# A gated network on TensorE: products with high halves ahead of those with low halves, the gate ahead of the other factor, banks waited for one by one

## The chip, the cores and the metric

The kernel runs on all 8 cores of one Trainium2 chip. Each core works on one batch element of 1024 tokens with 128 features, and nothing passes between the cores. The metric is the device time in microseconds of the slowest core. The median of the runs shown is 187.75 us (187.74 to 187.82, three runs).

## What is computed

An encoder of four layers with linear attention works on the layer-normalised input; its output is layer-normalised and added to the input. After that comes the part which the change touches, a network of five matrix products with ternary weights:

```
h = silu(x @ w1.T * s1) * (x @ w2.T * s2)   # 128 -> 512, gate and up
h = gelu(h @ h1.T * sh1)                    # 512 -> 512
h = gelu(h @ h2.T * sh2)                    # 512 -> 512
y = h @ w3.T * s3                           # 512 -> 128
x = x + layernorm(y)                        # x was layer-normalised on the way in
```

## The kernel before, in words

**Staging.** Features lie on the partitions, tokens along the free side. The 1024 tokens are two tiles `t` of 512 (`NT`) and four segments `s` of 256; the 512 hidden features are four blocks `m` of 128 (`KB`). Every product of the network has 128 x 128 weights and 128 x 512 moving values and fills one of the eight PSUM banks.

**High and low halves.** TensorE takes fp32r operands. So that nothing is lost, each activation is split into a high half (rounded to fp32r) and a low half (the rest), and each product is made with both. `exact` (L907 to 912) issues them: high at L909, low at L912. A third product with a low half of the weights (L911) is in the code for weights that fp32r does not hold; the program reads a flag and branches around it. With these inputs the branch `exact_network` runs, so `lo` is None and each product is two matmuls with the same weights, high and then low.

**Where the halves come from.** For the gated products ScalarE copies the transposed tokens into `hhi` (`act_xhi`, L899) and VectorE subtracts to get `hlo` (`dve_xlo`, L904). For the first hidden layer ScalarE makes Silu of the gate (L941), VectorE the product with the other factor (`dve_gate`, L948), ScalarE the high half `ahi` (L955), and GpSimd or VectorE the low half `alo` (L960). For the second hidden layer and the output ScalarE applies Gelu twice, first in full into `g32` (L998), then rounded into the high half (L999), and VectorE subtracts (L1012).

**Order.** Each engine runs one queue in the order written out in the block at the end of the file; semaphores join the engines. TensorE's order is `pe_network`: the transposes of segments 0 and 1, the final product of segment 3, the gated products of tile 0 (`pe_gated`), the first three k of its first hidden layer (`pe_hidden1`), the transposes of segments 2 and 3 (`pe_xnt`, L893), the fourth k, mixed with the gated products of tile 1, its first hidden layer, then the second hidden layers (`pe_hidden2_first`, `pe_hidden2`) and the output (`pe_down`, `pe_out_tokens`). A wait in that queue holds everything behind it.

**Waits before the change.** The gated products wait once for `xlo_done`. ScalarE's Silu waits for `gu_mm`, which counts pairs of gate and up. `pe_hidden1` waits for `gr_done` (the gate products that read the banks it will overwrite) once for all of its blocks, and `pe_hidden` waits before each `k` for the low half. The tokens of segments 2 and 3 take their inverse root from GpSimd (`pool_rsqrt`, L778 and L780) and are normalised by VectorE (`dve_xn`, L877).

Of the kernel before, what the change touches and what calls it, by code (L numbers as in the profile page):

```python
# [11 lines left out]
ACT = mybir.ActivationFunctionType  # L12
# [3 lines left out]
CORES, T, D, H, L, HID = 8, 1024, 128, 16, 4, 512  # L16
P = 128
# [4 lines left out]
SPT = NT // SEG  # L22
# [3 lines left out]
KB = HID // P  # L26
# [10 lines left out]
OG, OU, OH1, OH2, OD = 0, HID, 2 * HID, 2 * HID + KB * HID, 2 * HID + 2 * KB * HID  # L37
# [4 lines left out]
VS1, VB1, VS2, VB2, VBO, VB2F, VSF, VBF, VG, VU, VH1, VH2 = 0, 4, 8, 12, 16, 20, 24, 25, 26, 30, 34, 38  # L42
# [21 lines left out]
def after(engine, sem, count):  # L64

    if count > 0:
        engine.wait_ge(sem, count)


def encoder_ffn(nc, x, consts, embed, wpack, vecs, brow, fpack, out):  # L70
    with ExitStack() as ctx:
        def sb(name, shape, dt=F32, to=ctx):
            return to.enter_context(nc.sbuf_tensor(name, shape, dt))

        def sem(name):
            return ctx.enter_context(nc.semaphore(name))
# [12 lines left out]
        hhi, hlo = sb("hhi", [P, T], F32R), sb("hlo", [P, T], F32R)  # L89
# [4 lines left out]
        ahi, alo = sb("ahi", [P, KB, T], F32R), sb("alo", [P, KB, T], F32R)  # L94
# [21 lines left out]
        ghi, glo = sb("ghi", [P, KB, T], F32R), sb("glo", [P, KB, T], F32R)  # L116
        g32 = sb("g32", [P, 4, NT])
# [41 lines left out]
        gu_mm, sg_done, gr_done, grhi_done, grlo_done = *sems("gu_mm sg_done gr_done"), *(  # L159
            [sem(f"{n}{m}") for m in range(KB)] for n in ("grhi_done", "grlo_done"))  # L160
        h1_mm, g1_done, g1lo_done, h2_mm, g2_done, g2lo_done = sems("h1_mm g1_done g1lo_done h2_mm g2_done g2lo_done")
# [579 lines left out]

        FIN, XNT = (1, 2, 6, 7), (5, 0, 6, 7)
        S = 2 * L

        def sc(a, s):
# [156 lines left out]
            dve.tensor_tensor(hlo[:, seg(s)], xnt(s), hhi[:, seg(s)], ALU.subtract).then_inc(xlo_done, 1)  # L904


        def exact(pe, out_ap, lo, w, xh, xl, start, stop):  # L907

            pe.matmul(out_ap, fhi[:, w], xh, start=start, stop=False)  # L909
            if lo is not None:  # L910
                pe.matmul(out_ap, lo[:, w], xh, start=False, stop=False)  # L911
            return pe.matmul(out_ap, fhi[:, w], xl, start=False, stop=stop)  # L912

        def gu_bank(t, m):

            return 2 * m if t == 0 else 4 + 2 * (m % 2)

        def pe_gated(t, lo, blocks):
            pe = nc.tensor
            for m in blocks:  # L920
                n = KB * t + m
                if m == 0:
                    pe.wait_ge(xlo_done, SPT * (t + 1))
                if t == 0 and m == 3:

                    pe.wait_ge(u_done, SEGS)
                if t == 1:

                    pe.wait_ge(gr_done, n - 1)
                for k, w0 in ((0, OG), (1, OU)):  # L930
                    w = slice(w0 + m * P, w0 + (m + 1) * P)
                    last = exact(pe, bank(gu_bank(t, m) + k), lo, w, hhi[:, tile(t)], hlo[:, tile(t)], True, True)
                last.then_inc(gu_mm, 1)

        def act_gated(t, blocks):
            act = nc.scalar
            for m in blocks:
                n = KB * t + m
# [23 lines left out]
        def pe_hidden(t, lo, w0, hi, low, lo_done, done, ks, blocks):  # L962

            pe = nc.tensor
            for k in ks:
                pe.wait_ge(*lo_done(k))
                for m in blocks:
                    w = slice(w0 + k * HID + m * P, w0 + k * HID + (m + 1) * P)
                    last = exact(pe, bank(4 * t + m), lo, w, hi[:, k, tile(t)], low[:, k, tile(t)], k == 0, k == KB - 1)
                    if k == KB - 1:  # L970
                        last.then_inc(done, 1)

        def pe_hidden1(t, lo, ks, blocks=range(KB)):

            nc.tensor.wait_ge(gr_done, 2 if t == 0 else KB + 3 + blocks[-1] // 2)
            pe_hidden(t, lo, OH1, ahi, alo, lambda k: (grlo_done[k], t + 1), h1_mm, ks, blocks)

        def pe_hidden2(t, lo, blocks):

            for m in blocks:  # L980
                pe_hidden(t, lo, OH2, ghi, glo, lambda k: (g1lo_done, KB * t + k + 1), h2_mm, range(KB), range(m, m + 1))

        def pe_hidden2_first(lo):

            for r in range(KB):
                pe_hidden(0, lo, OH2, ghi, glo, lambda k: (g1lo_done, r + 1), h2_mm, range(r, r + 1), range(r))
                pe_hidden(0, lo, OH2, ghi, glo, lambda k: (g1lo_done, r + 1), h2_mm, range(r + 1), range(r, r + 1))

        def act_hidden(t, vs, mm, hi, done, slot_free, blocks=range(KB)):

            act = nc.scalar
            for m in blocks:
                n = KB * t + m
                act.wait_ge(mm, n + 1)

                act.wait_ge(*slot_free(n))
                scale = vec[:, vs + m:vs + m + 1]
                act.activation(g32[:, n % 4, :], bank(4 * t + m), ACT.Gelu, scale=scale)  # L998
                act.activation(hi[:, m, tile(t)], bank(4 * t + m), ACT.Gelu, scale=scale).then_inc(done, 1)  # L999

        def act_hidden1(t):
            act_hidden(t, VH1, h1_mm, ghi, g1_done, lambda n: (grlo_done[n], 2) if n < KB else (g1lo_done, n - KB + 1))

        def act_hidden2(t, blocks):
            act_hidden(t, VH2, h2_mm, ahi, g2_done, lambda n: (g1lo_done, KB + n + 1) if n < KB else (g2lo_done, n - KB + 1), blocks)

        def dve_hidden_lo(t, hi, low, ready, done, blocks=range(KB)):
            dve = nc.vector
# [46 lines left out]
        def pe_network(lo):  # L1055
            pe_xnt(0)
            pe_warm_up(KEEP_WARM // 4)
            pe_xnt(1)
            pe_final(3)
            pe_gated(0, lo, range(KB))  # L1060
            pe_hidden1(0, lo, range(KB - 1))
            pe_xnt(2)
            pe_xnt(3)
            pe_hidden1(0, lo, range(KB - 1, KB), range(2))
            pe_gated(1, lo, range(2))

# [12 lines left out]
            pe_down(1, lo)  # L1079
            pe_out_tokens(2)  # L1080
            pe_out_tokens(3)
# [496 lines left out]
```

## Time and profile before

| | us |
|---|---|
| median of the runs | 187.75 |
| the profiled execution, in all | 186.56 |
| span of its slowest core (7) | 184.8 |
| spans of the cores | 183.1 to 184.8 |
| TensorE busy on core 7 | 171.2 |
| VectorE, ScalarE, GpSimd busy on core 7 | 140.6, 128.3, 74.5 |

The network takes the span from about 128 us on. A span runs from the first to the last instruction of a core; what lies around it is in the time of the execution. "PE" in the rows is TensorE's matmul, "PEld" its weight load, DVE is VectorE, ACT ScalarE, POOL GpSimd. Matmuls overlap: the duration of one, about 0.39 us for 512 columns, is longer than the step from one start to the next, about 0.23 us, and a pause is read from the idle time in brackets or from the starts.

### The profile page before, as it was taken

How to read it: one execution, taken by the hardware profiler on the slowest of the kernel's cores; microseconds unless marked ns; L12 is line 12 of the kernel's file. 1: busy time of each engine (PE TensorE's matmuls, PEld its weight loads, DVE VectorE, ACT ScalarE, POOL GpSimd, SP SyncE). 2: the span in 40 equal slices, each digit the busy share in tenths (PEclk: the TensorE clock that was granted, in tenths of full speed). 3: DMA queues.
4: the chain of work that ended last, by engine and by line, in shares of the span. 5: the costliest groups of instructions: out<-in, count | busy, mean ns of one | idle time of the engine just before them, and what ended most of it. 6: DMA issues, size and time to landing. Idle time of an engine off the chain costs nothing.

```text
span 184.8 us, 3107 instructions; the slowest of 8 cores (183.1 to 184.8 us)
## 1 busy us (share of the span) xinstructions
PE 171.2 (93%) x970; PEld 143.4 (78%) x970; DVE 140.6 (76%) x357; ACT 128.3 (69%) x324; POOL 74.5 (40%) x100
## 2 busy tenths in 40 slices
PE   7789999999999999999999999997989889999970
PEld 7668878879978778978889868997857668888840
DVE  6875976996886998987889876986688483555354
ACT  2456676867976856976887876859580489998461
POOL 2373347374567373486456537101566020000020
PEclk9999999999999999999999999999699999999999
DMA  3899714000023000000000000000000000000011
GB/s 104 225 310 329 260 26 151 4 0 0 2 49 125 2 0 0 5 0 0 0 0 4 2 0 0 4 0 5 0 0 0 0 0 4 0 2 0 0 56 58
DMA packets 2904, 7.97 MB, mean 43 GB/s; under 512 B 452, under 2 KB 1220, under 8 KB 2760
## 3 DMA queue, kind: packets, MB, share of 16 engines
q1 hardware_dynamic: 2744, 7.75, 13.8%
q8 instruction: 8, 0.13, 0.3%
q14 instruction: 8, 0.07, 0.1%
q10 hardware_dynamic: 144, 0.02, 0.1%
HBM read 7.25 MB, written 0.52 MB: 42 GB/s over the span
## 4 chain that ended last, share of the span: by engine, by line
PE 68%; DVE 16%; ACT 9%; DMA 3%; issue 2%; POOL 0%; DVEq 0%; ACTq 0%
PE bank L909 9%; PE bank L592 9%; PE bank L912 8%; DVE alo L392 5%; PE bank L648 4%; PE bank L676 4%; PE bank L580 3%; PE bank L657 3%; PE bank L698 3%; PE bank L699 3%; DMA vec<-vecs 3%; PE bank L621 2%; PE bank L623 2%; PE bank L622 2%; PE bank L615 2%
## 5 line engine op out<-in xcount | busy, mean ns | idle before, releaser
L340 POOL TENSOR_TENSOR hlo<-hf,hhi 127x256 fp32r<-127x256 f32 x28 | 20.5, 740 | 14.5 <-DVE hf L333 13.7
L528 POOL TENSOR_TENSOR wlo<-wall,whi 128x512 fp32r<-128x512 f32 (+1 forms) x12 | 14.3, 1191 | 18.1 <-ACT whi L438 18.1
L459 ACT ACTIVATE bank<-bank 128x256 f32<-128x256 f32 x32 | 11.7, 365 | 12.2 <-PE bank L592 11.9
L323 DVE TENSOR_TENSOR hhi<-xc,bank 127x256 fp32r<-127x256 f32 x32 | 13.4, 418 | 8.6 <-ACT bank L464 8.3
L592 PE MATMUL bank<-sq,ones 128*128 128x256 f32 x64 | 19.0, 399 | 1.0 <-ACT sq L453 0.8
L392 DVE SCALAR_TENSOR_TENSOR alo<-bank,ahi 128x512 fp32r<-128x512 f32 x32 | 19.6, 677 | 0.0
L501 ACT ACTIVATE ahi<-bank 128x512 fp32r<-128x512 f32 x32 | 16.5, 603 | 3.6 <-PE bank L707 3.6
L909 PE MATMUL bank<-ahi,fhi 128*128 128x512 f32 x40 | 16.0, 401 | 2.4 <-POOL alo L960 0.9
L621 PE MATMUL bank<-ahi,whi 128*128 128x256 f32 (+1 forms) x52 | 16.9, 326 | 0.4 <-DVE alo L392 0.4
L698 PE MATMUL bank<-hhi,whi 128*128 128x256 f32 x64 | 17.2, 305 | 0.1
L453 ACT ACTIVATE sq<-xc 128x256 f32<-128x256 f32 x27 | 10.9, 413 | 9.0 <-DVE xc L398 5.4
L622 PE MATMUL bank<-ahi,wlo 128*128 128x256 f32 (+1 forms) x52 | 15.9, 305 | 0.0
L623 PE MATMUL bank<-alo,whi 128*128 128x256 f32 (+1 forms) x52 | 15.9, 305 | 0.0
L699 PE MATMUL bank<-hhi,wlo 128*128 128x256 f32 x64 | 15.7, 281 | 0.0
L912 PE MATMUL bank<-alo,fhi 128*128 128x512 f32 x40 | 15.6, 391 | 0.0
L515 POOL TENSOR_TENSOR sq<-xc 128x256 f32<-128x256 f32 x9 | 5.5, 612 | 20.9 <-DVE xc L398 9.0
L544 POOL TENSOR_TENSOR flo<-fw,fhi 128x512 fp32r<-128x512 f32 x11 | 13.8, 1277 | 0.0
L998 ACT ACTIVATE g<-bank,vec 128x512 f32<-128x512 f32 x16 | 11.5, 718 | 3.3 <-PE bank L912 3.2
L592 PEld LDWEIGHTS bank<-sq,ones 128*128 128x128 f32 x64 | 10.2, 189 | 4.6 <-ACT sq L453 3.2
L698 PEld LDWEIGHTS bank<-hhi,whi 128*128 128x128 f32 x64 | 12.1, 189 | 1.5 <-DVE hf L333 0.8
L909 PE MATMUL bank<-ghi,fhi 128*128 128x512 f32 x32 | 12.6, 395 | 0.0
L912 PE MATMUL bank<-glo,fhi 128*128 128x512 f32 x32 | 12.6, 392 | 0.0
(164 smaller groups left out, 496.7 us busy)
## 6 DMA issues: line engine op xcount, KB each, us to landing
fw<-fpack SPq DMA_DIRECT2D x1, 2816.0 KB, 16.0
wall<-wpack SPq DMA_DIRECT2D x3, 448.0 KB, 4.4
wall<-wpack SPq DMA_DIRECT2D x4, 320.0 KB, 6.9
xt<-x SPq DMA_DIRECT2D x2, 256.0 KB, 4.7
emb<-embed SPq DMA_DIRECT2D x2, 256.0 KB, 5.4
out<-ob SPq DMA_DIRECT2D x4, 128.0 KB, 1.8
wall<-wpack SPq DMA_DIRECT2D x1, 256.0 KB, 8.5
wall<-wpack SPq DMA_DIRECT2D x1, 192.0 KB, 4.5
```

The lines of the kernel that those rows point to most:

```text
L340: engine.tensor_tensor(feats(hlo)[:, seg(s)], product, feats(hhi)[:, seg(s)], ALU.subtract).then_inc(lo_done[s], 1)
L392: dve.scalar_tensor_tensor(alo[:, m, tile(t)], bank(4 * t + m), 0.0, ahi[:, m, tile(t)], ALU.max, ALU.subtract).then_inc(rlo_done, 1)
L501: act.activation(ahi[:, m, tile(t)], bank(4 * t + m), ACT.Relu).then_inc(rhi_done, 1)
L528: pool.tensor_tensor(wlo[:, l % 2, cols], wall[:, l % 2, cols], whi[:, l % 2, cols], ALU.subtract).then_inc(done, 1)
L592: pe.matmul(rstd(j, s), ones[:, :], sq[:, seg(s)], start=True, stop=True).then_inc(var_done, 1)
L621: pe.matmul(out_ap, lhi, rhi, start=start, stop=False)
L622: pe.matmul(out_ap, llo, rhi, start=False, stop=False)
L623: return pe.matmul(out_ap, lhi, rlo, start=False, stop=stop)
L698: pe.matmul(o, whi[:, l % 2, w1_cols(m)], hhi[:, seg(s)], start=s % SPT == 0, stop=False)
L699: pe.matmul(o, wlo[:, l % 2, w1_cols(m)], hhi[:, seg(s)], start=False, stop=False)
L909: pe.matmul(out_ap, fhi[:, w], xh, start=start, stop=False)
L912: return pe.matmul(out_ap, fhi[:, w], xl, start=False, stop=stop)
```

## The change

- `exact` is parted into `exact_hi` and `exact_lo`.
- `pe_gated` waits for `xhi_done` first. In block 0 it issues gate high, up high, then waits for `xlo_done`, then gate low, up low. In the other blocks it issues gate high, gate low, up high, up low. Gate low raises a semaphore of its own, `gate_mm`, for which Silu now waits; VectorE's gate product waits for `gu_mm` as well.
- The transposed tokens of segment 1 go to bank 4, no longer bank 0, since bank 0 is now written before `xlo` has read them.
- `pe_hidden` waits for the high half of a `k`, issues the high products of all its blocks, waits for the low half and issues the low products. In the last `k` each block has its high and low product one behind the other, with the wait for the low half ahead of the first low product.
- The banks of the first hidden layer are waited for one by one (`free`): even banks for Silu, odd ones for the gate product. In tile 1 the first two `k` are issued block by block.
- Gelu is written first to the high half (with a semaphore of its own) and then in full. The low half still waits for both.
- `pe_down` waits for the high half, issues the high product, waits for the low half, issues the low product.

```diff
-        FIN, XNT = (1, 2, 6, 7), (5, 0, 6, 7)
+        FIN, XNT = (1, 2, 6, 7), (5, 4, 6, 7)
...
                 if m == 0:
-                    pe.wait_ge(xlo_done, SPT * (t + 1))
+                    pe.wait_ge(xhi_done, SPT * (t + 1))
...
-                for k, w0 in ((0, OG), (1, OU)):
-                    w = slice(w0 + m * P, w0 + (m + 1) * P)
-                    last = exact(pe, bank(gu_bank(t, m) + k), lo, w, hhi[:, tile(t)], hlo[:, tile(t)], True, True)
-                last.then_inc(gu_mm, 1)
+                gate, up = bank(gu_bank(t, m)), bank(gu_bank(t, m) + 1)
+                wg, wu = slice(OG + m * P, OG + (m + 1) * P), slice(OU + m * P, OU + (m + 1) * P)
+                exact_hi(pe, gate, lo, wg, hhi[:, tile(t)], True)
+                if m == 0:
+                    exact_hi(pe, up, lo, wu, hhi[:, tile(t)], True)
+                    pe.wait_ge(xlo_done, SPT * (t + 1))
+                exact_lo(pe, gate, wg, hlo[:, tile(t)], True).then_inc(gate_mm, 1)
+                if m > 0:
+                    exact_hi(pe, up, lo, wu, hhi[:, tile(t)], True)
+                exact_lo(pe, up, wu, hlo[:, tile(t)], True).then_inc(gu_mm, 1)
...
-                act.wait_ge(gu_mm, n + 1)
+                act.wait_ge(gate_mm, n + 1)
...
             dve.wait_ge(sg_done, n + 1)
+            dve.wait_ge(gu_mm, n + 1)
...
             for k in ks:
-                pe.wait_ge(*lo_done(k))
-                for m in blocks:
-                    w = slice(w0 + k * HID + m * P, w0 + k * HID + (m + 1) * P)
-                    last = exact(pe, bank(4 * t + m), lo, w, hi[:, k, tile(t)], low[:, k, tile(t)], k == 0, k == KB - 1)
-                    if k == KB - 1:
-                        last.then_inc(done, 1)
+                pe.wait_ge(*hi_done(k))
+                if k < KB - 1:
+                    for m in blocks:
+                        if k == 0 and free is not None:
+                            pe.wait_ge(*free(m))
+                        exact_hi(pe, bank(4 * t + m), lo, cols(k, m), hi[:, k, tile(t)], k == 0)
+                    pe.wait_ge(*lo_done(k))
+                    for m in blocks:
+                        exact_lo(pe, bank(4 * t + m), cols(k, m), low[:, k, tile(t)], False)
+                else:
+                    for n, m in enumerate(blocks):
+                        exact_hi(pe, bank(4 * t + m), lo, cols(k, m), hi[:, k, tile(t)], False)
+                        if n == 0:
+                            pe.wait_ge(*lo_done(k))
+                        exact_lo(pe, bank(4 * t + m), cols(k, m), low[:, k, tile(t)], True).then_inc(done, 1)
...
-            nc.tensor.wait_ge(gr_done, 2 if t == 0 else KB + 3 + blocks[-1] // 2)
+            def free(m):
+                return (gr_done if m % 2 else sg_done, KB * t + 2 * t + m // 2 + 1)
...
-                act.activation(g32[:, n % 4, :], bank(4 * t + m), ACT.Gelu, scale=scale)
-                act.activation(hi[:, m, tile(t)], bank(4 * t + m), ACT.Gelu, scale=scale).then_inc(done, 1)
+                act.activation(hi[:, m, tile(t)], bank(4 * t + m), ACT.Gelu, scale=scale).then_inc(hi_done, 1)
+                act.activation(g32[:, n % 4, :], bank(4 * t + m), ACT.Gelu, scale=scale).then_inc(done, 1)
...
             for k in range(KB):
+                w = slice(OD + k * D, OD + (k + 1) * D)
+                pe.wait_ge(g2hi_done, KB * t + k + 1)
+                if k == 0:
+                    pe.wait_ge(g2_done, KB * t + 1)
+                exact_hi(pe, bank(4 * t), lo, w, ahi[:, k, tile(t)], k == 0)
                 pe.wait_ge(g2lo_done, KB * t + k + 1)
-                w = slice(OD + k * D, OD + (k + 1) * D)
-                last = exact(pe, bank(4 * t), lo, w, ahi[:, k, tile(t)], alo[:, k, tile(t)], k == 0, k == KB - 1)
+                last = exact_lo(pe, bank(4 * t), w, alo[:, k, tile(t)], k == KB - 1)
...
-            pe_hidden1(1, lo, range(2), range(2))
-            pe_hidden1(1, lo, range(2), range(2, KB))
+            for m in range(KB):
+                pe_hidden1(1, lo, range(2), range(m, m + 1))
```

## Rows read from the trace of the kernel before

**Rows 1.** Page of core 7: busy us (share of the span), instructions
```profile
PE 171.2 (93%) x970; PEld 143.4 (78%) x970; DVE 140.6 (76%) x357; ACT 128.3 (69%) x324; POOL 74.5 (40%) x100
```

**Rows 2.** Chain that ended last, core 7: start us, us, engine, tile, line
```profile
142.31 0.70 POOL rx L780
143.03 0.61 DVE xn L877 x2
...
149.99 0.76 DVE g L948
...
177.13 0.70 DVE alo L1012
```

**Rows 3.** Timeline of TensorE, core 0: start us, us, operation [idle before <-releaser]
```profile
135.49 0.47 PE L909 MATMUL bank<-ahi,fhi 128*128 128x512 f32 x1 [0.90 <-POOL alo L960]
...
142.01 0.44 PE L893 MATMUL bank<-eye,xn 128*128 128x128 f32 x2 [0.60 <-DVE xn L877]
...
142.98 0.40 PE L912 MATMUL bank<-alo,fhi 128*128 128x512 f32 x1
143.38 0.50 PE L909 MATMUL bank<-hhi,fhi 128*128 128x512 f32 x1
...
147.91 0.40 PE L912 MATMUL bank<-hlo,fhi 128*128 128x512 f32 x1
149.11 0.50 PE L909 MATMUL bank<-ahi,fhi 128*128 128x512 f32 x1 [0.80 <-DVE g L948]
149.44 0.39 PE L912 MATMUL bank<-alo,fhi 128*128 128x512 f32 x1
...
156.50 0.40 PE L909 MATMUL bank<-ghi,fhi 128*128 128x512 f32 x1
...
167.50 0.40 PE L909 MATMUL bank<-ahi,fhi 128*128 128x512 f32 x1
...
176.19 0.50 PE L909 MATMUL bank<-ahi,fhi 128*128 128x512 f32 x1 [0.69 <-DVE alo L1012]
176.52 0.40 PE L912 MATMUL bank<-alo,fhi 128*128 128x512 f32 x1
```

**Rows 4.** Stretch, core 7: us, busy PE PEld DVE ACT POOL, PEclk, DMA, GB/s
```profile
132.00:136.00 4.00, 4.00 (x16) 3.06 (x14) 2.44 (x8) 2.23 (x4) 1.51 (x4) 0.80 0.00 0
```

**Rows 5.** Timeline of TensorE, core 7, first transposes and gated products
```profile
128.50 0.41 PE L893 MATMUL bank<-eye,xn 128*128 128x128 f32 x2 [1.12 <-DVE xn L877]
...
132.25 0.63 PE L909 MATMUL bank<-hhi,fhi 128*128 128x512 f32 x1
132.68 0.63 PE L912 MATMUL bank<-hlo,fhi 128*128 128x512 f32 x1
```

**Rows 6.** Cores: span and mean granted clock
```profile
core 3: 184.4 us, clock 0.997
...
core 7: 184.8 us, clock 0.991
```

**Rows 7.** Timeline of VectorE, core 0
```profile
132.55 0.75 DVE L948 SCALAR_TENSOR_TENSOR g<-bank,vec,sg 128x512 f32<-128x512 f32 x1
...
142.90 0.42 DVE L904 TENSOR_TENSOR hlo<-bank,hhi 128x256 fp32r<-128x256 f32 x1 [0.61 <-ACT hhi L899]
...
148.30 1.52 DVE L948 SCALAR_TENSOR_TENSOR g<-bank,vec,sg 128x512 f32<-128x512 f32 x2 [0.68 <-ACT sg L941]
```

**Rows 8.** Timeline of VectorE, core 7, first gate product
```profile
134.06 0.75 DVE L948 SCALAR_TENSOR_TENSOR g<-bank,vec,sg 128x512 f32<-128x512 f32 x1 [1.06 <-ACT sg L941]
```

**Rows 9.** Timeline of ScalarE, core 0
```profile
144.62 0.69 ACT L941 ACTIVATE sg<-bank,vec 128x512 f32<-128x512 f32 x1 [1.75 <-PE bank L912]
...
150.50 1.28 ACT L1279 ACT_TABLE_LOAD   x1
```

**Rows 10.** Timeline of GpSimd, core 0
```profile
147.77 1.28 POOL L960 TENSOR_TENSOR alo<-g,ahi 128x512 fp32r<-128x512 f32 x1 [6.45 <-ACT ahi L955]
```

**Rows 11.** Waits, core 7: engine, line, waited for, us in total, times, longest
```profile
ACT g L998 <- PE bank L912: 3.2, 3, 1.5
```

More of the change, by code:

```diff
@@ L158, in encoder_ffn @@
         xn_done, xnt_mm, xhi_done, xlo_done = sems("xn_done xnt_mm xhi_done xlo_done")
-        gu_mm, sg_done, gr_done, grhi_done, grlo_done = *sems("gu_mm sg_done gr_done"), *(
+        gate_mm, gu_mm, sg_done, gr_done, grhi_done, grlo_done = *sems("gate_mm gu_mm sg_done gr_done"), *(
             [sem(f"{n}{m}") for m in range(KB)] for n in ("grhi_done", "grlo_done"))
-        h1_mm, g1_done, g1lo_done, h2_mm, g2_done, g2lo_done = sems("h1_mm g1_done g1lo_done h2_mm g2_done g2lo_done")
+        h1_mm, g1hi_done, g1_done, g1lo_done = sems("h1_mm g1hi_done g1_done g1lo_done")
+        h2_mm, g2hi_done, g2_done, g2lo_done = sems("h2_mm g2hi_done g2_done g2lo_done")
         y_mm, yf_done, yt_mm, yst_done, yag_done, vy_done, lny_done, ry_done, ob_done, stored = sems(
@@ L904, in dve_xlo, with exact_hi @@
             dve.tensor_tensor(hlo[:, seg(s)], xnt(s), hhi[:, seg(s)], ALU.subtract).then_inc(xlo_done, 1)
-        def exact(pe, out_ap, lo, w, xh, xl, start, stop):
+        def exact_hi(pe, out_ap, lo, w, xh, start):
             pe.matmul(out_ap, fhi[:, w], xh, start=start, stop=False)
@@ L911, in exact, with exact_lo @@
                 pe.matmul(out_ap, lo[:, w], xh, start=False, stop=False)
+        def exact_lo(pe, out_ap, w, xl, stop):
             return pe.matmul(out_ap, fhi[:, w], xl, start=False, stop=stop)
+        def exact(pe, out_ap, lo, w, xh, xl, start, stop):
+            exact_hi(pe, out_ap, lo, w, xh, start)
+            return exact_lo(pe, out_ap, w, xl, stop)
         def gu_bank(t, m):
@@ L960, in gate_lo, with pe_hidden, cols @@
             engine.tensor_tensor(alo[:, m, tile(t)], g32[:, n % 4, :], ahi[:, m, tile(t)], ALU.subtract).then_inc(grlo_done[m], 1)
-        def pe_hidden(t, lo, w0, hi, low, lo_done, done, ks, blocks):
+        def pe_hidden(t, lo, w0, hi, low, hi_done, lo_done, done, ks, blocks, free=None):
             pe = nc.tensor
+            def cols(k, m):
+                return slice(w0 + k * HID + m * P, w0 + k * HID + (m + 1) * P)
             for k in ks:
-                pe.wait_ge(*lo_done(k))
-                for m in blocks:
-                    w = slice(w0 + k * HID + m * P, w0 + k * HID + (m + 1) * P)
-                    last = exact(pe, bank(4 * t + m), lo, w, hi[:, k, tile(t)], low[:, k, tile(t)], k == 0, k == KB - 1)
-                    if k == KB - 1:
-                        last.then_inc(done, 1)
+                pe.wait_ge(*hi_done(k))
[13 more added lines that the diff above has]
+                        exact_lo(pe, bank(4 * t + m), cols(k, m), low[:, k, tile(t)], True).then_inc(done, 1)
@@ L973, in pe_hidden1 @@
         def pe_hidden1(t, lo, ks, blocks=range(KB)):
-            nc.tensor.wait_ge(gr_done, 2 if t == 0 else KB + 3 + blocks[-1] // 2)
-            pe_hidden(t, lo, OH1, ahi, alo, lambda k: (grlo_done[k], t + 1), h1_mm, ks, blocks)
+            def free(m):
+                return (gr_done if m % 2 else sg_done, KB * t + 2 * t + m // 2 + 1)
+            pe_hidden(t, lo, OH1, ahi, alo, lambda k: (grhi_done[k], t + 1), lambda k: (grlo_done[k], t + 1), h1_mm, ks, blocks, free)
         def pe_hidden2(t, lo, blocks):
@@ L980, in pe_hidden2 @@
             for m in blocks:
-                pe_hidden(t, lo, OH2, ghi, glo, lambda k: (g1lo_done, KB * t + k + 1), h2_mm, range(KB), range(m, m + 1))
+                pe_hidden(t, lo, OH2, ghi, glo, lambda k: (g1hi_done, KB * t + k + 1), lambda k: (g1lo_done, KB * t + k + 1), h2_mm,
+                          range(KB), range(m, m + 1), lambda m: (g1_done, KB * t + m + 1))
         def pe_hidden2_first(lo):
             for r in range(KB):
-                pe_hidden(0, lo, OH2, ghi, glo, lambda k: (g1lo_done, r + 1), h2_mm, range(r, r + 1), range(r))
@@ L987, in pe_hidden2_first @@
-                pe_hidden(0, lo, OH2, ghi, glo, lambda k: (g1lo_done, r + 1), h2_mm, range(r + 1), range(r, r + 1))
-        def act_hidden(t, vs, mm, hi, done, slot_free, blocks=range(KB)):
+                hi_done, lo_done = (lambda k: (g1hi_done, r + 1)), (lambda k: (g1lo_done, r + 1))
+                pe_hidden(0, lo, OH2, ghi, glo, hi_done, lo_done, h2_mm, range(r, r + 1), range(r))
+                pe_hidden(0, lo, OH2, ghi, glo, hi_done, lo_done, h2_mm, range(r + 1), range(r, r + 1), lambda m: (g1_done, m + 1))
@@ L991, in act_hidden @@
+        def act_hidden(t, vs, mm, hi, hi_done, done, slot_free, blocks=range(KB)):
             act = nc.scalar
@@ L997, in act_hidden @@
                 scale = vec[:, vs + m:vs + m + 1]
-                act.activation(g32[:, n % 4, :], bank(4 * t + m), ACT.Gelu, scale=scale)
-                act.activation(hi[:, m, tile(t)], bank(4 * t + m), ACT.Gelu, scale=scale).then_inc(done, 1)
+                act.activation(hi[:, m, tile(t)], bank(4 * t + m), ACT.Gelu, scale=scale).then_inc(hi_done, 1)
+                act.activation(g32[:, n % 4, :], bank(4 * t + m), ACT.Gelu, scale=scale).then_inc(done, 1)
         def act_hidden1(t):
-            act_hidden(t, VH1, h1_mm, ghi, g1_done, lambda n: (grlo_done[n], 2) if n < KB else (g1lo_done, n - KB + 1))
+            act_hidden(t, VH1, h1_mm, ghi, g1hi_done, g1_done, lambda n: (grlo_done[n], 2) if n < KB else (g1lo_done, n - KB + 1))
         def act_hidden2(t, blocks):
-            act_hidden(t, VH2, h2_mm, ahi, g2_done, lambda n: (g1lo_done, KB + n + 1) if n < KB else (g2lo_done, n - KB + 1), blocks)
+            act_hidden(t, VH2, h2_mm, ahi, g2hi_done, g2_done, lambda n: (g1lo_done, KB + n + 1) if n < KB else (g2lo_done, n - KB + 1), blocks)
         def dve_hidden_lo(t, hi, low, ready, done, blocks=range(KB)):
```

## The prediction

> **What bounds the kernel now.** I read the page first, then the spans of the cores, then the chain that ended last from 128 us on, then each engine's timeline of the network, on core 7 (the slowest) and on core 0 (an undisturbed one). TensorE is busy 93% of the span [rows 1], so a gain can only come from the places where it stands. The chain shows those in the network: it leaves TensorE for the token chain (GpSimd's power, VectorE's normalisation, the transpose), for VectorE's gate product, and for VectorE's last low half [rows 2]. On core 0 they are five pauses [rows 3]: 0.90 us before 135.49, until GpSimd has the low half of block 0; 0.60 before 142.01, until xn of the last segment is there; a short one before 143.38 (the step from 142.98 is 0.40 and not 0.23), until xlo; 0.80 before 149.11, until the gate product; 0.69 before 176.19, until the last low half. After a pause the next step is long as well: 149.11 to 149.44 is 0.33, against a mean of 0.228 from 149.44 to 156.50 (31 steps). From 149.11 to 171 TensorE never stops, and ScalarE and VectorE run beside it.
>
> Core 7 has one thing more: its granted clock is 0.80 in the stretch from 132 to 136 [rows 4], so its first gated products step at 0.43 [rows 5], the 1.2 GHz level. It spans 184.8; core 3, without that, spans 184.4 [rows 6]. The sum is made against this execution: its slowest core spans 184.8, it took 186.56 in all, and the median of the runs is 187.75, 1.19 above. I carry differences over.
>
> **The change part by part.** No matmul, activation or subtraction is added or taken away; only order and waits change. I keep core 0's times.
>
> Gated products, first half. Gate and up start on xhi, at best at the end of the preceding final products, and the gate's Silu starts after 3 matmuls and not 4 (first block) or after 2 and not 4 (the others). So Silu 1 comes 2 steps, 0.46 us, earlier. That buys little here: gate product 0 starts at 132.55 with no idle time before it [rows 7], as VectorE is still at u of segment 3. It ends at 133.30 as before, ScalarE's copy to ahi and GpSimd's low half follow it, and they start as before. On core 7 it is otherwise: there the gate product did wait 1.06 us for Silu [rows 8], because the gated products ran at 0.43; gate first gives back one such step, 0.43 to 0.46, and the whole token chain behind it (gate, low halves, xn, transposes) follows in the order of the VectorE queue.
>
> First hidden layer, first half. The four high products of k=0 (4 x 0.23 = 0.91) fill the 0.90 pause before 135.49. But the next thing in TensorE's order is the transpose of segments 2 and 3, and these wait for xn, which hangs on GpSimd's power [rows 2]. So on core 0 the 0.9 us is spent again as a longer pause at 140.1 to 142.01: the gain is 0. On core 7 it is the 0.45 by which that chain came earlier.
>
> Gated products, second half. xlo of segment 3 is one subtraction behind xhi, from 142.90 to 143.32 [rows 7], so with xhi alone the pause before 143.38 goes: 0.40 - 0.23 = 0.17, and the long step behind it, 0.11. Gate 0 ends one step earlier: Silu of block 4 goes from 144.62 [rows 9] to about 144.1 (0.28 + 0.23), Silu 5 comes 0.28 + 2 x 0.23 = 0.74 earlier, gate product 5 and Silu 6 with it. The gate products of blocks 6 and 7, now 148.30 and about 149.06 [rows 7], become about 147.6 and 148.3.
>
> First hidden layer, second half. TensorE ends the gated products 0.28 earlier, at 147.87 (147.91 + 0.23 - 0.28). It then waits bank by bank: Silu 6 (about 147.55), gate product 6 (148.33), Silu 7 (148.3), gate product 7 (149.07). Block 0's second low product, at 148.56, needs GpSimd's low half of block 1, which was 147.77 + 1.28 [rows 10] and comes 0.74 earlier, 148.3. Each bank is free before its turn (block m comes at 147.87 + 0.91 m), so the pause from 148.15 to 149.11, 0.96, goes with the long step, 0.11. What is late next is ScalarE: the table load of 150.50 [rows 9] comes only 0.74 earlier, while TensorE comes 0.28 + 0.96 + 0.11 = 1.35 earlier. That is covered: ScalarE waited 3.2 us, in three waits, for TensorE in the Gelu stage [rows 11].
>
> Second hidden layer and output. Hi before the full Gelu: the low half still waits for both, so it isn't earlier. The stream was unbroken, so nothing is won until the last block: there the high product no longer stands behind the low half. It cost 176.19 to 176.52, 0.33, then 0.39 for the last; now the last one runs after a pause, 0.50, so 0.33 + 0.39 - 0.50 = 0.22 is saved. The table load of ScalarE behind the last Gelu ends at about the same time, so it is no more.
>
> Waits. By the loops, the executed path gains 71 waits on TensorE: 2 gated, 21 first hidden, 38 second hidden, 10 output. Nearly all are fulfilled when reached. Bounds: the second hidden layer waits ahead of every pair and steps at 11.00/48 = 0.2292, the first hidden one at 0.2277 with few waits inside [rows 3]. That is 0.003 us a wait, 0.2 in all. The other end is that a wait breaks the stream and costs the long step, 0.11. I take 0.2, as those waits are of the same kind; below zero is excluded, as a fulfilled wait frees nothing.
>
> Every matmul has a weight load of its own, 970 and 970 [rows 1], also where high and low with the same weights follow each other, so parting them costs no load. The Trainium skill ("TensorE: Matmul & The Clock Gate", "Step-by-step: what each phase is for") says that loads are separate so that weights can stay for many matmuls; by that a parted pair would pay a second load, at most 88 of them at 143.4/970 = 0.148 us, 13 us if nothing covered them. The trace disagrees, and the sum takes 0. The change also adds 8 increments, behind the gate products; the four increments in the last 8 of the 32 matmuls up to 156.50 leave their step at 0.228 [rows 3]. The same page ("The cost: per-tile semaphore tail") puts 26.3 ns on each increment of packed tiles, which would be an estimated 0.21 us; the rows show none of it, and the sum takes 0.
>
> **Sum.** An undisturbed core: 0.28 + 1.07 + 0.22 - 0.2 = 1.37, rounded 1.4. Core 7: 1.4 + 0.45 = 1.85. So core 7 goes from 184.8 to 182.95 and core 3 from 184.4 to 183.0: the slowest is 1.8 lower. 187.75 - 1.8 = 185.95, and I say 185.9, as not all 71 waits stand on the path. If the slowest core of an unprofiled run is undisturbed it is 186.35; with the waits at nothing on a core like 7 it is 185.7.
>
> **The rivals.**
> A clock fall in the new pause. Between 140.1 and 142.2 TensorE now does four transposes and stands the rest, where it stood 0.60. On core 7 the clock fell behind a pause of 1.12 us and the first four transposes [rows 5]; core 3 had no such fall. If it fell here, 8 to 10 products of 142.2 onward would cost 0.43 and not 0.23, 1.6 to 2.0 us on the stretch that feeds Silu: about 187.6, no change.
> Waits that break the stream: the slower case. Place: second hidden layer and output, where a high and a low wait now stand inside each pair. Price: 0.11 each. It decides from 1.8 / 71 = 0.026 a wait, one broken in four. One in two gives 36 x 0.11 = 4 and 189.9. Against it: the stretch from 156.50 had a wait for every pair and stepped at 0.229.
> Waits at a mild price, 0.006 to 0.02: 0.4 to 1.4 lost, 186.2 to 187.2.
> ScalarE binds: then the Gelu stage gives only 0.74 + 0.22 of it, 186.6. Against it: the 3.2 us [rows 11].
> The change does not do what it says, as the token chain eats the first 0.9: that is in the forecast for undisturbed cores; were the second half's 0.96 eaten too, 187.3.
>
> **How the numbers follow.** The forecast (185.5 to 186.4) 0.68; mild price 0.12; clock 0.09; ScalarE or the eaten second pause 0.06; broken stream 0.05. The range 185.5 to 187.1 takes in the first, the milder waits and ScalarE, some 0.83. Faster and slower count from 0.2% (0.38 us), about what a measurement of this kernel can tell from no change: faster 0.84, same 0.10, slower 0.06.
>
> **What would show it.** Right: no pause of TensorE from 142.2 to the end of the first hidden layer; the pause at 135 gone and that of the transposes about 0.9 longer on undisturbed cores; Silu 4 one step behind the low gate product; the table load before Gelu 0.7 earlier and the start of the second hidden layer 1.3; the last high product ahead of the last low half. Wrong: a step over 0.235 in the second hidden layer; a granted clock under 1 between 140 and 147; a pause that ends on Silu or GpSimd's low half in the second half; ScalarE without idle time in the Gelu stage.

## The result and the profile after

The changed kernel takes 185.56 us (median of six, 185.16 to 185.75), beside 187.59 (median of six, 186.86 to 187.82) for the kernel before. The ratio is 0.9895, with an interval from 0.9874 to 0.9915: 2.0 us less, between 1.6 and 2.4 by the interval. 185.56 lies just above the low end of the range, 185.5. The profiled execution took 185.16; its slowest core spans 183.4 and not 184.8.

The page of core 1, the slowest, answers to [rows 1]:

```profile
span 183.4 us, 3120 instructions; the slowest of 8 cores (181.5 to 183.4 us)
PE 172.0 (94%) x970; PEld 145.4 (79%) x970; DVE 140.7 (77%) x357; ACT 128.6 (70%) x324; POOL 74.4 (41%) x100
```

The work is the same, 970 matmuls with 970 weight loads. The cores answer to [rows 6]:

```profile
core 1: 183.4 us, clock 0.985
...
core 3: 181.5 us, clock 0.992
...
core 6: 181.5 us, clock 0.991
```

Core 1 is the one on which the granted clock fell to half this time. I call this the fall. Its stretches (us; busy PE, PEld, DVE, ACT, POOL; granted clock) answer to [rows 4]:

```profile
130.00:132.00 2.00, 2.00 (x11) 2.00 (x11) 1.23 (x4) 1.40 (x2) 0.73 (x1) 0.52 0.00 0
132.00:136.00 4.00, 4.00 (x16) 3.21 (x16) 3.12 (x11) 2.57 (x5) 1.78 (x4) 0.81 0.00 0
```

Core 6 is undisturbed. Its TensorE timeline answers to [rows 3], that of core 0 before. The cores start the network at different times, so I compare times from the first transpose of the tokens: 128.10 on this core, 128.07 on core 0 before, so that these two can be read side by side.

```profile
128.10 0.41 PE L894 MATMUL bank<-eye,xn 128*128 128x128 f32 x2 [1.12 <-DVE xn L878]
...
134.15 1.08 PE L910 MATMUL bank<-ahi,fhi 128*128 128x512 f32 x4
135.33 1.19 PE L915 MATMUL bank<-alo,fhi 128*128 128x512 f32 x4
136.36 1.08 PE L910 MATMUL bank<-ahi,fhi 128*128 128x512 f32 x4
...
139.09 1.07 PE L915 MATMUL bank<-alo,fhi 128*128 128x512 f32 x4
140.83 0.41 PE L894 MATMUL bank<-eye,xn 128*128 128x128 f32 x2 [0.67 <-DVE xn L878]
141.94 0.44 PE L894 MATMUL bank<-eye,xn 128*128 128x128 f32 x2 [0.70 <-DVE xn L878]
...
142.92 0.39 PE L915 MATMUL bank<-alo,fhi 128*128 128x512 f32 x1
143.14 0.63 PE L910 MATMUL bank<-hhi,fhi 128*128 128x512 f32 x2
...
147.56 0.40 PE L915 MATMUL bank<-hlo,fhi 128*128 128x512 f32 x1
147.79 0.42 PE L910 MATMUL bank<-ahi,fhi 128*128 128x512 f32 x1
...
155.09 0.40 PE L910 MATMUL bank<-ghi,fhi 128*128 128x512 f32 x1
...
166.10 0.40 PE L910 MATMUL bank<-ahi,fhi 128*128 128x512 f32 x1
...
173.93 0.40 PE L910 MATMUL bank<-ahi,fhi 128*128 128x512 f32 x1
...
174.78 0.49 PE L915 MATMUL bank<-alo,fhi 128*128 128x512 f32 x1 [0.46 <-DVE alo L1044]
```

Of the five pauses of before, the one ahead of the first hidden layer is filled by four high products (134.15); only about 0.26 of it is left ahead of their low products (135.33). It has moved to the transposes, which wait twice (0.67 and 0.70), where they waited 0.60 once. The step from 142.92 to 143.14 is 0.22, where it was 0.40. From 147.56 to 147.79 there is no pause; 0.80 stood there, with a long step behind it. The last block still waits, but only its low product does. Between 147.79 and 155.09 lie 32 steps of 0.228, between 155.09 and 166.10 48 of 0.2294: the waits inside the pairs have not lengthened the step.

The other engines of core 6 answer to [rows 7, 9, 10]. VectorE, gate products:

```profile
132.49 1.40 DVE L962 SCALAR_TENSOR_TENSOR g<-bank,vec,sg 128x512 f32<-128x512 f32 x2
...
147.49 1.51 DVE L962 SCALAR_TENSOR_TENSOR g<-bank,vec,sg 128x512 f32<-128x512 f32 x2 [0.59 <-ACT sg L954]
```

GpSimd, low half of block 1:

```profile
146.96 1.30 POOL L974 TENSOR_TENSOR alo<-g,ahi 128x512 fp32r<-128x512 f32 x1 [5.72 <-ACT ahi L969]
```

ScalarE, Silu of blocks 4 and 5 and the table load:

```profile
144.04 1.39 ACT L954 ACTIVATE sg<-bank,vec 128x512 f32<-128x512 f32 x2 [1.25 <-PE bank L915]
149.69 1.28 ACT L1315 ACT_TABLE_LOAD   x1
```

With the 0.03 between the two first transposes taken off, Silu of block 4 is 0.61 earlier (144.62 to 144.04), and the last gate products, the low half of block 1 and the table load are each 0.84 earlier (148.30, 147.77 and 150.50 before).

Up to the output all undisturbed cores agree within 0.05; the end of the span is that of most of them. From the first transpose of the tokens, in us, worked out from the timelines (start of the transposes of segment 3; last start of the gated products; first start of the second hidden layer; last four transposes of the output; end of the span):

| | transposes, segment 3 | gated, last | second hidden | output | end |
|---|---|---|---|---|---|
| before | 13.93 | 19.83 | 28.42 | 49.31 | 55.08 |
| after | 13.85 | 19.46 | 27.00 | 47.65 | 53.37 |
| gain | 0.08 | 0.37 | 1.42 | 1.66 | 1.71 |

These columns are the yardstick for the experiments; a single time of the slowest core moves by more than most of the effects.

### The profile page after: what moved, and what is told of

Same layout as the page of the kernel before. It is cut to its first block, busy times and chain, and to the rows that moved or that the text cites. A ratio compares the mean times of both kernels' runs of the same rounds, so it can differ in the third digit from the quotient of the medians.

```text
span 183.4 us, 3120 instructions; the slowest of 8 cores (181.5 to 183.4 us)
## 1 busy us (share of the span) xinstructions
PE 172.0 (94%) x970; PEld 145.4 (79%) x970; DVE 140.7 (77%) x357; ACT 128.6 (70%) x324; POOL 74.4 (41%) x100
## 4 chain that ended last, share of the span: by engine, by line
PE 72%; DVE 15%; ACT 9%; issue 2%; POOL 1%; DVEq 0%; ACTq 0%; POOLq 0%
PE bank L910 9%; PE bank L593 9%; PE bank L915 8%; DVE alo L393 5%; PE bank L649 4%; PE bank L677 4%; PE bank L581 4%; PE bank L551 4%; PE bank L658 3%; PE bank L699 3%; PE bank L700 3%; PE bank L622 2%; PE bank L624 2%; PE bank L623 2%; PE bank L616 2%; PE bank L708 2%
## 5 line engine op out<-in xcount | busy, mean ns | idle before, releaser
L460 ACT ACTIVATE bank<-bank 128x256 f32<-128x256 f32 x32 | 11.7, 365 | 12.2 <-PE bank L593 11.8
L915 PE MATMUL bank<-alo,fhi 128*128 128x512 f32 x40 | 13.8, 394 | 0.5 <-DVE alo L1044 0.5
L910 PE MATMUL bank<-ahi,fhi 128*128 128x512 f32 x40 | 13.8, 394 | 0.0
L465 ACT ACTIVATE bank<-bank 128x256 f32<-128x256 f32 x32 | 11.9, 373 | 0.7
```

## The experiments

**The banks waited for together again.** The rest of the change stays.

```diff
+            nc.tensor.wait_ge(gr_done, 2 if t == 0 else KB + 3 + blocks[-1] // 2)
...
-            for m in range(KB):
-                pe_hidden1(1, lo, range(2), range(m, m + 1))
+            pe_hidden1(1, lo, range(2), range(2))
+            pe_hidden1(1, lo, range(2), range(2, KB))
```

> The changed kernel with one part undone: the banks of the first hidden layer are waited for once per call (gate product 2, or 6 and 7) and its second tile goes two blocks at a time, as before. Theory (each pause has its own remover): on an undisturbed core TensorE stands after the gated products of tile 1 until gate product 6, about 0.5 us, and the step behind it is 0.1 longer; the start of the second hidden layer, counted from the first transpose of the tokens, goes from 27.0 to about 27.6 us; the time to about 186.2. Rival (gate first and xhi alone won it, the banks were free anyway): 27.0, 185.6.

184.89 (one run; 187.17 before beside it); the second hidden layer starts at 27.59 and the output is at 48.25, both 0.6 later than after. The single time, below the 186.2 that was expected, doesn't show it; the traces do. TensorE, core 3:

```profile
147.71 0.39 PE L915 MATMUL bank<-hlo,fhi 128*128 128x512 f32 x1
148.45 0.73 PE L910 MATMUL bank<-ahi,fhi 128*128 128x512 f32 x2 [0.36 <-DVE g L962]
149.02 0.62 PE L915 MATMUL bank<-alo,fhi 128*128 128x512 f32 x2
```

The pause on the gate product is back: 148.45 - 147.71 is 0.74, 0.51 over a step, and the two steps behind it take 0.57, 0.11 over. Waiting for the banks one by one is worth 0.6. The 1.07 of the sum needs Silu to come earlier as well.

**Gate and up together again.** TensorE waits for xlo first, Silu for the pair.

```diff
-                    pe.wait_ge(xhi_done, SPT * (t + 1))
+                    pe.wait_ge(xlo_done, SPT * (t + 1))
...
-                act.wait_ge(gate_mm, n + 1)
+                act.wait_ge(gu_mm, n + 1)
```

with gate high, gate low, up high, up low in every block. Two things are undone here at once, the start on xhi and the gate ahead of the other factor.

> The changed kernel with one part undone: the gated products wait for xlo, go gate high, gate low, up high, up low in every block, and Silu waits for the pair. Theory: the pause ahead of the gated products of tile 1 is back (0.17 and 0.11), Silu 6 comes as late as before, and block by block only hides a part: the second hidden layer starts about 27.65 us after the first transpose and not 27.0, time about 186.2. The first half (up to the transposes of segments 2 and 3) does not move by more than 0.1 on an undisturbed core, since GpSimd and the token chain set it. Rival (the banks one by one carry all): 27.0. Rival (gate first helps the first half too, on every core): those transposes come 0.4 later.

186.48 (one run). The second hidden layer starts at 27.77 and the output is at 48.44, 0.78 later; the transposes of segment 3 are at 13.95, the gated products end at 19.85, as before the change. Half of the loss (0.39) is there when the gated products end; the rest is a pause behind them, 148.44 - 147.94 = 0.50 on core 2, where the first bank waits for Silu of block 6, which comes 0.8 later than after:

```profile
143.42 0.50 PE L910 MATMUL bank<-hhi,fhi 128*128 128x512 f32 x1
...
147.94 0.39 PE L915 MATMUL bank<-hlo,fhi 128*128 128x512 f32 x1
148.44 0.47 PE L910 MATMUL bank<-ahi,fhi 128*128 128x512 f32 x1
```

**Low right behind high again**, in `pe_hidden` and `pe_down`.

```diff
-                pe.wait_ge(*hi_done(k))
...
+                pe.wait_ge(*lo_done(k))
+                for m in blocks:
+                    if k == 0 and free is not None:
+                        pe.wait_ge(*free(m))
+                    last = exact(pe, bank(4 * t + m), lo, cols(k, m), hi[:, k, tile(t)], low[:, k, tile(t)], k == 0, k == KB - 1)
```

> The changed kernel with one part undone: in the hidden layers and the output each low product stands right behind its high one and the low half is waited for ahead of both. Theory: the 0.9 us pause ahead of the first hidden layer is back, the one ahead of the transposes of segments 2 and 3 is gone for it, and these come at the same time (12.74 and 13.86 us after the first); the second hidden layer starts 0.0 to 0.2 later (GpSimd's low half of block 1), and the end 0.22 more: 0.2 to 0.45 in all. Rival (filling that pause is worth its 0.9 us): 0.9 later from the transposes on.

185.35 (one run); 27.14 and 48.03, so 0.14 later at the second hidden layer and 0.38 at the output. TensorE, core 2 (first transpose at 128.41):

```profile
135.61 0.50 PE L910 MATMUL bank<-ahi,fhi 128*128 128x512 f32 x1 [1.00 <-POOL alo L974]
...
141.19 0.38 PE L894 MATMUL bank<-eye,xn 128*128 128x128 f32 x2
142.22 0.44 PE L894 MATMUL bank<-eye,xn 128*128 128x128 f32 x2 [0.65 <-DVE xn L878]
...
175.22 0.50 PE L910 MATMUL bank<-ahi,fhi 128*128 128x512 f32 x1 [0.69 <-DVE alo L1036]
```

The first hidden layer starts 1.16 later (7.21 against 6.05), and still the transposes are where they are in the changed kernel (142.22 - 128.41 = 13.81). So the high products that fill the first pause win nothing there, as forecast. Of the 0.38, 0.14 comes at the start of tile 1's first hidden layer, where a pair now waits for GpSimd's low half of block 1, and 0.24 at the last block.

**More fulfilled waits.** Ahead of every wait in `pe_hidden` and `pe_down` stand two more on semaphores that have long been at their value. The two functions execute 124 waits, so these are 248 more on TensorE's path, not the 214 that the text below counts.

```diff
+                pe.wait_ge(ones_set, 1)
+                pe.wait_ge(nz_done, 1)
                 pe.wait_ge(*hi_done(k))
```

> The changed kernel with two more waits, on semaphores raised long before, ahead of every wait of the hidden layers and the output: 214 more on TensorE's path. By the price of 0.003 us a wait that the sum took: 0.6 us longer, the step of the second hidden layer 0.234 and not 0.229. By a price of nothing: within 0.1 us. By the mild rival (0.006 to 0.02): 1.3 to 4.3 longer. By the rival of broken streams (0.11 for one in two): some 12 longer.

184.94 (one run); the second hidden layer is 0.12 later, the output 0.19, the end 0.24. That is 0.24 / 248 = 0.001 us a wait in the mean, by which the 71 waits of the change cost 0.07. But it isn't spread over them. TensorE, core 5:

```profile
155.81 0.40 PE L910 MATMUL bank<-ghi,fhi 128*128 128x512 f32 x1
...
166.82 0.40 PE L910 MATMUL bank<-ahi,fhi 128*128 128x512 f32 x1
```

In these 48 steps of the second hidden layer lie 100 of the added waits, and the step is 11.01/48 = 0.2294, as without them; 0.234 was the sign of the price that the sum took. The delay comes at two places, about 0.13 at the second block of tile 1's first hidden layer and 0.09 at the last low product; why there was not tried. A wait that is fulfilled doesn't break the stream.

**The pauses of the transposes filled.** The last k of blocks 0 and 1 goes ahead of the transposes, one block ahead of each segment's pair.

```diff
+            pe_hidden1(0, lo, range(KB - 1, KB), range(1))
             pe_xnt(2)
+            pe_hidden1(0, lo, range(KB - 1, KB), range(1, 2))
             pe_xnt(3)
-            pe_hidden1(0, lo, range(KB - 1, KB), range(2))
```

> The changed kernel with the last k of the first hidden layer's blocks 0 and 1 (tile 0) moved: block 0 ahead of the transpose of segment 2, block 1 between the two transposes. Theory: the pauses of 0.67 and 0.70 us, into which the first 0.9 us went, take 0.46 of work each; the gated products of tile 1 then start at xhi of segment 3, 0.3 earlier, less a long step of 0.1: the second hidden layer 0.2 earlier than in the changed kernel (26.8 us after the first transpose and not 27.0), the time 0.2 lower, about 185.4. Rival (Silu or ScalarE's queue sets tile 1, not TensorE): 27.0, no change. Rival (the added work delays the transposes): 27.1 or later.

184.63 (four runs; ratio to before 0.9874, 0.9828 to 0.9919). The second hidden layer starts at 26.80, the span ends at 53.17: 0.2 earlier. TensorE, core 0:

```profile
140.78 0.41 PE L894 MATMUL bank<-eye,xn 128*128 128x128 f32 x2 [0.18 <-DVE xn L878]
140.95 0.47 PE L910 MATMUL bank<-ahi,fhi 128*128 128x512 f32 x1
141.26 0.40 PE L915 MATMUL bank<-alo,fhi 128*128 128x512 f32 x1
141.89 0.44 PE L894 MATMUL bank<-eye,xn 128*128 128x128 f32 x2 [0.24 <-DVE xn L878]
142.81 0.73 PE L910 MATMUL bank<-hhi,fhi 128*128 128x512 f32 x2 [0.47 <-ACT hhi L900]
```

Four products lie in the pauses, 0.9 us of work, but only 0.2 is won, as expected: next comes the wait for the high half of the tokens.

**Warm-up products around the first transposes.** Four ahead of the transpose of segment 0, and three, not two, between it and segment 1.

```diff
+            pe_warm_up(4)
             pe_xnt(0)
-            pe_warm_up(KEEP_WARM // 4)
+            pe_warm_up(KEEP_WARM // 2 - 1)
```

> The changed kernel with 4 warm-up products in the 1.12 us pause ahead of the first transpose of the tokens and 3 in place of 2 between that and the second; nothing else. Theory (the slowest core is mostly one whose clock fell behind that pause, a fall worth 1.0 to 1.25 us): no core falls there, undisturbed cores do not move (first transpose to the end of the span 53.4 us), and the slowest core comes about 0.8 us lower: 184.8. Rival (the fall hangs on something else): cores still fall to 1.2 GHz around 130 us and the time stays at 185.6. Rival (the warm-ups delay the transposes): the first transpose comes up to 0.2 later.

Both of the last two together:

> The changed kernel with both: block 0 and 1 of the last k in the pauses of the transposes of segments 2 and 3, and the warm-ups ahead of those of segments 0 and 1. Theory: the two add, 0.2 and 0.8 below the changed kernel: about 184.6. Rival (a core that keeps its clock gains nothing from the first): 184.8. Rival (neither): 185.6.

The changed kernel again on the same chip:

> The changed kernel itself once more, beside the others on one chip: 185.2 to 185.8, second hidden layer 27.0 us after the first transpose on an undisturbed core, one or more cores with a fall of the clock around 130 us.

Medians 184.30 (six runs), 184.41 (six), and 185.03 (four) for the changed kernel, beside 187.05 for the kernel before; the ratios are 0.9875 (0.9825 to 0.9924), 0.9871 (0.9827 to 0.9914) and 0.9871 (0.9824 to 0.9919). By these the three can't be told apart. In the traces they can: no core of either warmed kernel shows the clock fall, two of the eight of the changed kernel do. On undisturbed cores the warm-ups alone change nothing: every column up to the output is 0.32 less, as the first transpose itself comes that much later behind them, and the shortest span is 181.5 with them and 181.4 without. Nor is the slowest core always one with the fall: in the profile of the changed kernel taken again it is core 2, 183.9, which shows none but starts its first transpose at 130.51, where the others do at 128.07 to 129.18.

**The warm-ups taken out.** To see what the change is worth on a core with the fall, as the prediction gave it an extra 0.45, I took out the two warm-ups between the transposes of segments 0 and 1 in three kernels: before, after, and after with gate and up together.

```diff
             pe_xnt(0)
-            pe_warm_up(KEEP_WARM // 4)
```

> The kernel before without the two warm-up products between the transposes of segments 0 and 1, so that more cores should show the clock fall behind these transposes. Times from the first transpose of the tokens to the last transposes of the output: an undisturbed core of the kernel before took 49.31, its core 7 with the fall 50.58. If the missing warm-ups bring the fall, most cores take about 50.6, with the granted clock at 0.5 in a stretch of about 3 us after 130; if they don't matter for it, no more than one core in four shows it. This run is the base for the next one.

> The changed kernel without the same two warm-ups. It tells what the change is worth on a core with the clock fall. The prediction gave such a core 0.45 more than an undisturbed one, as the gate is one step of 0.43 earlier; the undisturbed gain measured 1.66 at the last transposes of the output. By that the cores with the fall come at 50.6 - 1.66 - 0.45 = 48.5 after the first transpose. If the extra isn't there (the chain waits on something else than Silu once Silu comes earlier), they come at 50.6 - 1.66 = 48.9 or a little above.

> The changed kernel with xlo waited for first and Silu on the pair of gate and up, as in the earlier experiment, and without the two warm-ups. The difference to the run before it is what gate first is worth on a core with the fall. Without the fall it was 0.78 at the last transposes of the output. By the prediction's extra it is 0.78 + 0.45 = 1.2, so 49.7 against 48.5; without the extra it is about 0.8.

One run each: 187.95, 185.99, 187.31. Five, eight and seven of the eight cores show the fall. It doesn't begin at the same point on all of them, and what it costs hangs on that; so I compare first the cores on which it costs most, as it covers the first gated product and some ten behind it. That product then starts 3.2 us behind the first transpose, where undisturbed cores have 2.5 (before, and with up) or 2.2 (after). Their stretches have the columns as above. Before, core 6:

```profile
132.00:134.00 2.00, 2.00 (x6) 1.56 (x5) 0.92 (x5) 0.58 (x1) 1.31 (x3) 0.50 0.00 0
```

After, core 6:

```profile
132.00:134.00 2.00, 2.00 (x7) 1.52 (x6) 1.21 (x6) 0.69 (x1) 1.26 (x3) 0.50 0.00 0
```

Gate and up together, core 5:

```profile
132.00:134.00 2.00, 2.00 (x6) 1.61 (x7) 1.44 (x8) 0.36 (x1) 1.51 (x3) 0.50 0.00 0
```

The first gate product in VectorE's timeline of the same cores. Before, first transpose at 128.13:

```profile
134.15 0.75 DVE L948 SCALAR_TENSOR_TENSOR g<-bank,vec,sg 128x512 f32<-128x512 f32 x1 [1.06 <-ACT sg L941]
```

After, first transpose at 128.09:

```profile
133.67 0.75 DVE L962 SCALAR_TENSOR_TENSOR g<-bank,vec,sg 128x512 f32<-128x512 f32 x1 [0.63 <-ACT sg L954]
```

Gate and up together, first transpose at 128.81:

```profile
134.81 0.75 DVE L958 SCALAR_TENSOR_TENSOR g<-bank,vec,sg 128x512 f32<-128x512 f32 x1 [1.06 <-ACT sg L950]
```

That is 6.02, 5.58 and 6.00 behind the first transpose: gate first brings 0.43, one step of 0.43, and VectorE's wait for Silu shrinks from 1.06 to 0.63. At the output the cores of this kind stand at 51.71 and 51.83 (two, before), 49.66 to 49.71 (four, after) and 50.97 and 51.02 (two, with up). The whole change is worth 51.77 - 49.68 = 2.09 there, 0.43 more than the 1.66 of an undisturbed core. Gate first (with the start on xhi) is worth 51.0 - 49.68 = 1.3, against 0.78.

Elsewhere the extra is another. Where the fall begins only behind the first gated product, which then starts as on an undisturbed core, the output stands at 50.68, 50.69 and 50.85 (three cores, before), 48.23 (one, after) and 49.88 to 50.01 (three, with up). There the change is worth about 2.5, some 0.85 more than undisturbed, and the gate product of the one core after, at 4.40, is not late at all, where those before stand at 5.07 to 5.36.

**The warm-ups in the kernel before.**

> The kernel before with four warm-up products ahead of the transpose of segment 0 and three, not two, between the transposes of segments 0 and 1, as was tried on the changed kernel. If the fall is what makes one core the slowest, no core shows it and the time is about 0.5 below the kernel before (186.5 against 187.0), as the mean of the slowest spans of the changed kernel went from 183.56 to 183.03 by it. If the slowest core is slow because it starts the network late, nothing changes (within 0.2).

186.18 (ten runs) beside 186.71 for the kernel before (thirteen), but the ratio is 1.0009, from 0.9966 to 1.0052. That takes in no change and the expected 0.5 less, so it stays open. No core of its profiled execution shows the fall, and the spans lie between 183.3 and 183.9.

## Why the prediction was right, and where it missed

**The time.** The forecast was 1.85 less, measured 2.0. An undisturbed core was to gain 1.37 and gains 1.66 at the output, so the sum was 0.3 short there, and the time came out only 0.06 above the lower bound of the range. The terms:

| | forecast | measured |
|---|---|---|
| first half | 0 | 0.08 |
| gated products, second half | 0.28 | 0.37 - 0.08 = 0.29 |
| first hidden layer, second half | 1.07 | 1.42 - 0.37 = 1.05 |
| second hidden layer and output | 0.22 | 1.66 - 1.42 = 0.24 |
| waits | -0.2 | 0 in the stream, at most -0.07 in all, inside the lines above |

**Mis-sized: the waits.** The step "0.003 us a wait, 0.2 in all" took the difference of two mean steps, 0.2292 and 0.2277, for the price of waits. The extra waits left the step of the second hidden layer at 0.2294, and cost 0.001 each in the mean over the whole path. The bound on the other side, a broken stream at 0.11 each, is out, and with it the slower rival and the mild price.

**Missed: gate first in the first half.** The prediction said that the gate product and what follows it "start as before", because VectorE was still at u. The first gate product starts at 132.49 and not 132.55, 0.09 earlier with the first transposes laid together, and the second follows with no pause. ScalarE shows why, before (core 0) and after (core 6):

```profile
131.83 0.69 ACT L941 ACTIVATE sg<-bank,vec 128x512 f32<-128x512 f32 x1 [0.45 <-PE bank L912]
```

```profile
131.42 1.28 ACT L954 ACTIVATE sg<-bank,vec 128x512 f32<-128x512 f32 x2
```

Before, Silu of block 0 ended at 131.83 + 0.69 = 132.52, 0.03 ahead of the gate product, so that product hung on Silu as well as on u, and no idle time in front of it was no proof of the contrary. The transposes of segment 3 come 0.08 earlier, and with gate and up together they don't. With this term and the waits at nothing, the forecast's terms give 0.08 + 0.28 + 1.07 + 0.22 = 1.65, beside the measured 1.66.

**Right: the eaten pause.** The first pause of 0.9 was worth nothing, which the run with low right behind high shows directly.

**Right: the second half.** Silu 4 came 0.61 earlier (forecast 0.51), gate products, low half and table load 0.84 (forecast 0.7 to 0.75), each 0.1 more, of which 0.08 was there at the transposes. TensorE doesn't stand from 142.92 to the last block. The pause needed both parts: with Silu early and the banks together 0.51 of it comes back, with the banks one by one and Silu late 0.27 (0.50 less a step). The undone parts add up to 0.60 + 0.78 + 0.38 = 1.76, beside the 1.66 of all; the pause behind the gated products counts in the first two. Gelu's new order was not undone by itself.

**A core with the fall: right in kind, the size by luck.** 0.45 more was forecast for the first gate product coming one step earlier. 0.43 was measured where the fall covers the first gated product and some ten more, with one step of 0.43 as its cause. But it is no constant: about 0.85 where the fall begins behind that product, and on core 7 itself the fall lay between the two cases. The two profiles of the kernels as they are could not show that: core 7 before is at 50.58, core 1 after at 48.78, 1.80 and so 0.14 more than an undisturbed core gains, but the fall came earlier in the second (the gated products start 3.11 behind the first transpose, and 2.75 in the first). The 2.0 of the median, 1.6 to 2.4 by its interval, can't tell the 1.66 of an undisturbed core from the 2.09 of a core with the fall.

**Not seen: the clock fall in the new pause.** In none of the 64 core records of the eight profiled runs that keep this pause did the clock fall behind the transposes of segments 2 and 3.

**Not seen: ScalarE as the bound in the Gelu stage.** It still waits there for TensorE, 2.8 us in three waits (core 1), where [rows 11] had 3.2:

```profile
ACT ahi L1030 <- PE bank L915: 2.8, 3, 1.5
```

On undisturbed cores (0 before, 6 after) the first of the three shrank from 0.52 to 0.18, the others stayed at 1.20 and 1.46, so the margin at the first is small. At the last block ScalarE has come level. The chain that ended last on core 6 now ends over ScalarE:

```profile
172.74 0.69 ACT ahi L1030
173.43 0.58 ACT g L1031
174.02 1.28 ACT L1323
175.32 0.39 ACT yf L1061
```

The table load ends at 175.30, the last low product at 174.78 + 0.49 = 175.27. The prediction had said that they end at about the same time. A faster last low half would win nothing until the load moves; that is read from the rows, and was not tried.

**The weight loads.** Weights were loaded 970 times for 970 matmuls, also with high and low parted. In tile 0 of the first hidden layer, where four high products stand ahead of four low ones, twelve steps take 139.09 - 136.36 = 2.73 us, 0.228 each, as they did in pairs. So parting cost no load. The Trainium skill ("TensorE: Matmul & The Clock Gate", "Step-by-step: what each phase is for") says that weights typically stay put across many matmuls. In this trace they don't, before or after the change: each matmul has a load of its own.

## What to carry to other kernels

A pause that is filled is won only if what comes next in the queue is ready: look which chain releases the next instruction (here the normalised tokens) before counting the pause as gain. Two waits that end nearly together, here the bank and Silu, are worth most when both are moved; undo them one by one to see what each holds. Where a clock fall hits some cores and not others, compare cores by the time from a common event and at the same point of the fall, not by the slowest spans. No idle time ahead of an instruction doesn't mean that its engine alone holds it: look when its input came.

## What the runs showed of the hardware

Fulfilled waits in TensorE's queue cost nothing that shows inside a stream: 100 more in 48 steps left the step at 0.2294. Over the whole network 248 more cost 0.24 us, 0.001 each in the mean.

The step behind a pause is long: 0.33 where steps are 0.23, also when the pause is as short as 0.36 (148.45 in the first experiment, two steps in 0.57).

The granted clock fell to the 1.2 GHz level behind the first transposes of the tokens, where TensorE had stood 1.12 and 0.30 us, in 11 of 64 core records with two warm-up products between them, in 20 of 24 without these (pauses of 1.12 and 0.74), and in none of 24 with seven around them, which left one pause of 0.39 to 0.49. It cost 0.9 to 1.3 us at the output with the two warm-ups, and 2.0 (after) to 2.5 (before) where it covered the first gated product and some ten more. Around the transposes of segments 2 and 3, with pauses of 0.67 and 0.70, it never fell (64 records).
